# Bias rows gathered by DMA replaced by one-hot products over biases that stay on 99 partitions

## The chip, the core and the metric

The kernel runs on one core of a Trainium2 chip. TensorE (PE) multiplies into eight PSUM banks, VectorE (DVE), ScalarE (ACT) and GpSimd (POOL) compute elementwise, SyncE (SP) issues most transfers, and 16 DMA engines move the data. The metric is the device time of one execution in microseconds. The profile shows one execution; its engine rows start from the beginning of its span.

## What is computed

Two graph layers over 128 nodes of 768 features and 2048 edges, all in float32:

```python
def _L0_gnn_ref(node_features, edge_index, edge_features, ...):
    nodes = node_features @ Wn.T + bn
    edge_proj = edge_features @ We.T + be
    for l in range(L):                       # L = 3
        msgs = nodes[src] + nodes[dst] + edge_proj
        agg = jax.ops.segment_sum(msgs, dst, num_segments=n)
        h = jnp.concatenate([nodes, agg], axis=-1) @ W1[l].T + b1[l]
        h = jax.nn.relu(_layernorm(h, ln_g[l], ln_b[l]))
        nodes = h @ W2[l].T + b2[l] + nodes
    qkv = nodes @ Wqkv.T + bqkv
    ...                                      # attention with 8 heads of 96
    return nodes + (attn @ Wo.T + bo)
h = jnp.maximum(_layernorm(x, axis=-1), 0.0)
x = x + _L0_gnn_ref(h, ...)
h = jnp.maximum(_layernorm(x, axis=-1), 0.0)
x = x + _L1_gnn_ref(h, src, dst, ...)        # attention over edges, no biases
```

The biases b1 (3 x 768), bn (768), b2 (3 x 768), bo (768) and bqkv (2304) are 8448 numbers, 66 rows of 128. They are random here.

## The kernel before

Nodes lie on the 128 partitions of a product's result, features along its columns, in two halves of 384 columns (512 and 256 in the first product of each layer), each half in a PSUM bank of its own. Weights stream in as 28 groups of 1152 KB through a ring of eight slots. Each group is two jobs. Of each job ScalarE makes a high part `w_hi` (L815) and VectorE the rest `w_lo` (L1058), and TensorE runs three passes over three chunks of 128 inputs: high by high (L384), low weights by high activations (L387), high weights by low activations (L395). Semaphores alone order the engines; each engine's program is written out by hand, in one row of work.

At the start SP issues the loads of the indices, of four parts of the edge features, of x and of the first two weight groups. VectorE turns the indices into one-hot columns (L997, L1032), normalises x (L1009 to L1022) and TensorE sums the edge features (L435), transposes the normalised x (L418), counts edges (L557) and begins the node product.

A bias is added on TensorE. It must reach all 128 rows of the result, in about float32 precision, through bf16 operands:

- `bias_sb` holds the 66 rows of 128 on 66 partitions. VectorE splits it into three bf16 parts whose sum is the bias: `bias_p[:, 0..2, :]` (L1003 to L1006).
- SP waits for that (`bias_split`) and for a cleared `brow`, and gathers the parts with nine transfers (L322) into nine partitions of `brow`: partitions 0 to 2 hold the parts of b1 and bn in a row, 32 to 34 those of b2 and bo, 64 to 66 those of bqkv. Only then does SP issue `we_sb` (L325) and the weight groups from the third on (L304 in the loop at L326).
- `pick` has, for each of the three places, a 128 x 128 matrix with ones on these three partitions (L988 to L992). `bias` (L366) multiplies it with the columns of `brow`, one product for a half of up to 512 columns (L374). The first call waits for `pick_ready` and for the nine transfers.

`bias` is called for the nodes' product (`nodes_shift`), for the first product of a layer or of the projections (`first_shift`), for four of the six projections (`project`) and at the output projection (`start_out`). The first call comes behind `turn_counts` (L491 to L499), ahead of the products with the low activations. At the end of each layer two calls of `nodes_shift`, two products of the nodes with the identity (L580) and two calls of `first_shift` follow each other, while VectorE normalises the layer's result (L1009 to L1022) before the transposes at L418. On VectorE the split stands between the one-hot columns of the targets and the statistics of x.

Of the kernel before, what the change touches and what calls it, by code (L numbers as in the profile page):

```python
# [14 lines left out]
D = 768  # L15
# [46 lines left out]

BIAS = {"1": (0, 0), "n": (0, L * D), "2": (32, 0), "o": (32, L * D), "qkv": (64, 0)}
BW = (L + 1) * D
BT = 5 * D + 2 * L * D
BR = BT // 128

def build(nc, x, idx, ef, wstream, we, wo, biases, small_in, out):
    ctx = ExitStack()
    with ctx:  # L70
# [3 lines left out]
        def sem(name):  # L74
            return ctx.enter_context(nc.semaphore(name))
# [67 lines left out]
        for name, width in SMALL.items():  # L143
# [6 lines left out]
        wt2 = small_at["wt"].rearrange("p (t o) -> p t o", t=2)  # L150
        bias_sb = sb("bias_sb", [BR, 128])
        bias_p = sb("bias_p", [BR, 3, 128], BF16)
        bias_r = sb("bias_r", [BR, 2, 128])
        brow = sb("brow", [128, BW], BF16)
        pick = sb("pick", [128, 3, 128], BF16)
        stats = sb("stats", [128, 2, 6])
# [44 lines left out]
            sem, ["in_x", "in_idx", "in_we", "in_wo", "in_small", "in_bias"])  # L201
        in_brow = [sem(f"in_brow{i}") for i in range(3)]
        in_ef = [sem(f"in_ef{i}") for i in range(4)]
# [8 lines left out]
        bias_split = sem("bias_split")  # L212
        brow_zero, pick_ready = sem("brow_zero"), sem("pick_ready")
        ef_psum, count_psum, vlr_psum = sem("ef_psum"), sem("count_psum"), sem("vlr_psum")
# [84 lines left out]
        @block.sync  # L299
        def _(sp):  # L300
            def load(g):
                if g >= SLOTS:
                    sp.wait_ge(lo_ready, 2 * (g - SLOTS) + 2)
                sp.dma_start(ring[:, g % SLOTS, :], wstream[g]).then_inc(in_slot[g % SLOTS], 16)  # L304

            sp.dma_start(idx_sb[:], idx).then_inc(in_idx, 16)
            for i in range(4):
                es = slice(EF_LOADS[i], EF_LOADS[i + 1])
                sp.dma_start(ef_sb[:, es, :], edge_rows(i)).then_inc(in_ef[i], 16)
                if i == 0:  # L310
                    sp.dma_start(x_sb[:], x).then_inc(in_x, 16)
                if i == 2:
                    load(0)
            for g in range(1, G_N):
                load(g)
            sp.wait_ge(bias_split, 1)
            sp.wait_ge(brow_zero, 1)
            r = 0
            for i, rows in enumerate(((L + 1) * C, (L + 1) * C, L * C)):

                for p in range(3):
                    sp.dma_start(brow[32 * i + p:32 * i + p + 1, 0:rows * 128].rearrange("o (r n) -> o r n", n=128),  # L322
                                 bias_p[r:r + rows, p, :]).then_inc(in_brow[i], 16)
                r += rows
            sp.dma_start(we_sb[:], we).then_inc(in_we, 16)  # L325
            for g in range(G_N, GROUPS):  # L326
                load(g)
            for i in range(wo_slots):
                sp.wait_ge(lo_ready, 2 * (GROUPS - SLOTS + i) + 2)
            sp.dma_start(wo_sb[:], wo).then_inc(in_wo, 16)  # L330
            for g in range(NG):
                sp.wait_ge(y_ready, g + 1)
                cs = slice(g * ZG * DH1, (g + 1) * ZG * DH1)
                sp.dma_start(out[:, cs], y[:, cs]).then_inc(stored, 16)
            sp.wait_ge(stored, 16 * NG)
# [3 lines left out]
        def _(pool):  # L339
# [10 lines left out]
            nc.gpsimd.memset(v_src[:], 0.0).then_inc(wbd_zero, 1)  # L350
            nc.gpsimd.memset(w_res[:], 0.0).then_inc(wbd_zero, 1)
            pool.wait_ge(consts, 3)
            nc.gpsimd.tensor_copy(identb[:], ident[:]).then_inc(identb_ready, 1)
# [9 lines left out]
        def _(pe):  # L363
            bias_seen = []

            def bias(bank, name, at, start=False, wide=HF):  # L366

                p, c = BIAS[name]
                if not bias_seen:
                    bias_seen.append(name)  # L370
                    pe.wait_ge(pick_ready, 4)
                    for i in range(3):
                        pe.wait_ge(in_brow[i], 48)
                pe.matmul(bank[:, 0:wide], pick[:, p // 32, :], brow[:, c + at:c + at + wide],  # L374
                          start=start, stop=False)

# [600 lines left out]
        def _(dve):  # L977
# [9 lines left out]

            V.memset(pick[:], 0.0).then_inc(pick_ready, 1)  # L988
            V.memset(brow[:], 0.0).then_inc(brow_zero, 1)
            dve.wait_ge(pick_ready, 1)  # L990
            for i in range(3):
                V.memset(pick[32 * i:32 * i + 3, i, :], 1.0).then_inc(pick_ready, 1)  # L992
            dve.wait_ge(in_idx, 16)
# [7 lines left out]

            dve.wait_ge(in_bias, 16)
            link(V.tensor_copy(bias_p[:, 0, :], bias_sb[:]))  # L1003
            link(V.tensor_tensor(bias_r[:, 0, :], bias_sb[:], bias_p[:, 0, :], ALU.subtract))
            link(V.tensor_copy(bias_p[:, 1, :], bias_r[:, 0, :]))
            V.tensor_tensor(bias_p[:, 2, :], bias_r[:, 0, :], bias_p[:, 1, :], ALU.subtract).then_inc(bias_split, 1)  # L1006

# [336 lines left out]
```

## Time and profile before

| | us |
|---|---|
| median of 3 runs | 154.43 |
| lowest and highest | 154.38, 154.94 |
| the profiled execution | 154.76 |
| its span | 152.6 |

| engine | busy us | share of the span |
|---|---|---|
| PE | 143.7 | 94% |
| PE's weight loads | 130.0 | 85% |
| DVE | 130.1 | 85% |
| ACT | 112.1 | 73% |
| POOL | 3.8 | 3% |

The profiled execution took 2.2 us more than its span, for what lies around the first and the last instruction, and 0.33 us more than the median. A row of the timeline is a start and a length in microseconds, then the engine, the line, the operation and its tiles, and how often it stands there in a row. `[0.35 <-DMA ...]` behind a row is how long the engine was idle before it and what released it. PEld is the weight load of TensorE, SPq the queue of SP. A matmul's length holds its drain, so matmuls in a row overlap by some 0.17 us. A float32 product of 128 columns may be two records. The name `shared` is a buffer that several tiles use in turn: edge features, one-hot columns and others. The tiles `aggT_hi` and `aggT_lo` also hold the transposed activations.

### The profile page before, as it was taken

The page shows a single profiled execution, that of the slowest core. Times are in us where ns is not written, and L with a number is a line of the kernel's source. Part 1 is how long each engine was busy: PE and PEld are TensorE (multiplying, and loading weights), DVE is VectorE, ACT ScalarE, POOL GpSimd, SP SyncE. Part 2 cuts the span into 40 slices and gives each one's busy share as a digit, 9 for nine tenths or more (in the row PEclk, how much of TensorE's full clock was granted, in tenths as well). Part 3 has the DMA queues.
Part 4 walks back from the last instruction along what each step waited for, and adds up shares of the span by engine and source line. Part 5 has one row for each costly group of instructions (what it writes and reads, how often), then busy time and mean ns, then how long its engine had stood idle before and what let it go on. Part 6 is the DMA issues. An engine that isn't in the chain of part 4 may idle for free.

```text
span 152.6 us, 2616 instructions
## 1 busy us (share of the span) xinstructions
PE 143.7 (94%) x956; PEld 130.0 (85%) x959; DVE 130.1 (85%) x226; ACT 112.1 (73%) x210; POOL 3.8 (3%) x16
## 2 busy tenths in 40 slices
PE   6989999999999999999999999999999999989980
PEld 6878889899869898869989877999999999969870
DVE  6986697899889889989979989979795997877584
ACT  3059525897788799879699759689679697638971
POOL 6000300000000000000000000000000000000000
PEclk9999999999999999999999999999999999999998
DMA  4999899999999999995896994096000000000002
GB/s 138 389 424 384 255 425 420 430 425 423 420 425 418 420 423 420 423 384 161 312 353 225 314 413 171 0 343 277 0 4 2 0 0 0 4 0 0 0 0 103
DMA packets 5857, 37.12 MB, mean 243 GB/s; under 512 B 1044, under 2 KB 1622, under 8 KB 2390
## 3 DMA queue, kind: packets, MB, share of 16 engines
q1 hardware_dynamic: 5625, 36.77, 61.1%
q10 hardware_dynamic: 221, 0.20, 0.4%
q8 instruction: 7, 0.11, 0.3%
q14 instruction: 4, 0.03, 0.1%
HBM read 36.52 MB, written 0.39 MB: 242 GB/s over the span
## 4 chain that ended last, share of the span: by engine, by line
PE 72%; DVE 9%; ACT 7%; SPq 4%; DMA 3%; issue 2%; ACTq 0%; DVEq 0%
PE bank L395 19%; PE bank L384 17%; PE bank L387 17%; SPq L322 4%; DMA brow<-bias_p 3%; PE bank L540 3%; PE bank L418 2%; ACT shared L945 2%; DVE shared L997 2%; ACT shared L936 2%; DVE xhat L1022 2%; PE bank L627 2%; PE bank L424 2%; ACT ring L955 2%; PE bank L453 2%
## 5 line engine op out<-in xcount | busy, mean ns | idle before, releaser
L1058 DVE TENSOR_TENSOR w_lo<-ring,w_hi 128x1152 fp32r<-128x1152 f32 (+2 forms) x52 | 69.0, 1352 | 5.6 <-ACT w_hi L815 5.5
L815 ACT CAST w_hi<-ring 128x1152 fp32r<-128x1152 f32 (+2 forms) x52 | 58.8, 1159 | 9.9 <-PE bank L395 5.3
L395 PE MATMUL bank<-w_hi,aggT_lo 128*128 128x384 f32 (+2 forms) x90 | 20.2, 339 | 0.0
L384 PE MATMUL bank<-w_hi,nodesT_hi 128*128 128x384 f32 (+2 forms) x78 | 19.5, 358 | 0.1
L387 PE MATMUL bank<-w_lo,nodesT_hi 128*128 128x384 f32 (+2 forms) x78 | 17.9, 337 | 0.0
L395 PE MATMUL bank<-w_hi,nodesT_lo 128*128 128x384 f32 (+2 forms) x78 | 17.8, 336 | 0.0
L387 PE MATMUL bank<-w_lo,aggT_hi 128*128 128x384 f32 (+2 forms) x72 | 17.5, 342 | 0.0
L384 PE MATMUL bank<-w_hi,aggT_hi 128*128 128x384 f32 (+2 forms) x72 | 16.7, 340 | 0.0
L395 PEld LDWEIGHTS bank<-w_hi,aggT_lo 128*128 128x128 f32 x90 | 15.4, 189 | 0.8
L387 PEld LDWEIGHTS bank<-w_lo,nodesT_hi 128*128 128x128 f32 x78 | 13.3, 189 | 1.0
L384 PEld LDWEIGHTS bank<-w_hi,nodesT_hi 128*128 128x128 f32 x78 | 12.8, 189 | 1.6 <-ACT nodesT_hi L793 0.6
L395 PEld LDWEIGHTS bank<-w_hi,nodesT_lo 128*128 128x128 f32 x78 | 13.5, 189 | 0.7
L387 PEld LDWEIGHTS bank<-w_lo,aggT_hi 128*128 128x128 f32 x72 | 12.3, 189 | 1.0 <-DVE w_lo L1058 0.4
L384 PEld LDWEIGHTS bank<-w_hi,aggT_hi 128*128 128x128 f32 x72 | 12.2, 189 | 0.8
L763 ACT ACTIVATE std<-mv,eps 128x1 f32<-128x1 f32 x5 | 1.5, 294 | 11.5 <-DVE mv L1012 11.5
L435 PE MATMUL bank<-shared 128*128 128x128 f32 x64 | 8.0, 278 | 0.7 <-DMA shared<-ef 0.7
L435 PEld LDWEIGHTS bank<-shared 128*128 128x128 f32 x64 | 7.5, 192 | 0.9 <-issue 0.9
L793 ACT CAST nodesT_hi<-bank 128x384 fp32r<-128x384 f32 x8 | 3.8, 480 | 4.5 <-PE bank L424 4.5
L773 ACT ACTIVATE hT<-bank,small 128x128 f32<-128x128 f32 x18 | 7.0, 480 | 0.0
L406 PE MATMUL bank<-ones 128*128 128x128 bf16 x70 | 5.8, 260 | 1.3 <-POOL ones L342 1.3
L418 PE MATMUL bank<-ident,xhat 128*128 128x128 f32 x30 | 5.9, 290 | 1.1 <-DVE xhat L1022 0.7
L406 PEld LDWEIGHTS bank<-ones 128*128 128x128 bf16 x70 | 5.4, 121 | 1.4 <-POOL ones L342 1.3
(145 smaller groups left out, 225.7 us busy)
## 6 DMA issues: line engine op xcount, KB each, us to landing
ring<-wstream SPq DMA_DIRECT2D x26, 1152.0 KB, 10.1
ring<-wo SPq DMA_DIRECT2D x1, 2304.0 KB, 8.5
shared<-ef SPq DMA_DIRECT2D x4, 512.0 KB, 6.2
we_sb<-we SPq DMA_DIRECT2D x1, 768.0 KB, 5.5
x_sb<-x SPq DMA_DIRECT2D x1, 384.0 KB, 4.8
out<-ring SPq DMA_DIRECT2D x3, 128.0 KB, 1.7
small<-small_in ACTq DMA_DIRECT2D x1, 161.0 KB, 3.9
brow<-bias_p SPq DMA_DIRECT2D x6, 6.0 KB
```

The lines of the kernel that those rows point to most:

```text
L322: sp.dma_start(brow[32 * i + p:32 * i + p + 1, 0:rows * 128].rearrange("o (r n) -> o r n", n=128), bias_p[r:r + rows, p, :]).then_inc(in_b ...
L384: pe.matmul(out, his[i], high_part(j)[:, i, :], start=start and i == 0, stop=False)
L387: pe.matmul(out, his[i], low_part(j)[:, i, :], start=False, stop=False)
L395: mm = pe.matmul(bank[:, 0:width(j)], los[i], high_part(j)[:, i, :], start=False, stop=stop and i == JU - 1)
L406: pe.matmul(banks[bank][:, 0:128], ones[:], ones[:], start=True, stop=True)
L418: mm = pe.transpose(turned(n, c)[1], xhat[:, c * 128:(c + 1) * 128], ident[:])
L435: mm = pe.matmul(banks[k][:, 0:128], ef_sb[:, j, k * 128:(k + 1) * 128], oh_dst[:, j, :], start=j == 0, stop=j == ET - 1)
L540: mm = pe.matmul(banks[AGG_BANKS[l][half]][:, c % HC * 128:(c % HC + 1) * 128], nodes[:, c * 128:(c + 1) * 128], mixT[:], start=True, stop ...
L773: nc.scalar.activation(out[:, c, :], src, ACT.Relu, scale=cols[:, l, c:c + 1], bias=cols[:, L + l, c:c + 1]).then_inc(done, 1)
L793: nc.scalar.copy(nodesT_hi[:, half * HC:(half + 1) * HC, :], bank3(4 + half, HC)).then_inc(nodesT_hi_ready, 1)
L815: nc.scalar.copy(high_part(j), loaded(j)).then_inc(hi_ready, 1)
L1058: V.tensor_tensor(low_part(j), loaded(j), high_part(j).bitcast(F32), ALU.subtract).then_inc(lo_ready, 1)
```

## The change

The biases stay where their load puts them. The host lays them out as 33 rows of 256 (row r holds rows r and 33 + r of the 66) and gives three copies one below the other, 99 partitions in all. VectorE makes, on partitions 0 to 32, the first bf16 part, on 33 to 65 the second and on 66 to 98 the third, all in the one tile `bias_p`, in four instructions over 99 x 256: a cast, and a subtraction that a column `less` of 0 or -1 turns on or off for each partition, twice. GpSimd makes `less` and `pick`, which has, in its column r, ones on partitions r, 33 + r and 66 + r. A product with column r of `pick`, repeated 128 times, as its stationary operand adds up the three parts of one row of 128 biases on all 128 rows of the result. So each call of `bias` is now two, three or four products of 128 columns each. `brow`, its clearing, the nine transfers and SP's two waits are gone, and so are the four clearings and fillings of `pick` on VectorE.

```diff
-BIAS = {"1": (0, 0), "n": (0, L * D), "2": (32, 0), "o": (32, L * D), "qkv": (64, 0)}
+BIAS = {"1": 0, "n": L * D, "2": (L + 1) * D, "o": (2 * L + 1) * D, "qkv": (2 * L + 2) * D}
+BR = (5 * D + 2 * L * D) // 256
+BP = 3 * BR
...
+        bias_sb = sb("bias_sb", [BP, 256])
+        bias_top = sb("bias_top", [BP, 2, 256], BF16)
+        bias_rest = sb("bias_rest", [BP, 256])
+        bias_p = sb("bias_p", [BP, 256], BF16)
+        less = sb("less", [BP, 2])
+        pick = sb("pick", [BP, BR], BF16)
...
-            sp.wait_ge(bias_split, 1)
-            sp.wait_ge(brow_zero, 1)
-            r = 0
-            for i, rows in enumerate(((L + 1) * C, (L + 1) * C, L * C)):
-
-                for p in range(3):
-                    sp.dma_start(brow[32 * i + p:32 * i + p + 1, 0:rows * 128].rearrange("o (r n) -> o r n", n=128),
-                                 bias_p[r:r + rows, p, :]).then_inc(in_brow[i], 16)
-                r += rows
             sp.dma_start(we_sb[:], we).then_inc(in_we, 16)
...
+            nc.gpsimd.memset(less[:], -1.0).then_inc(less_step, 1)
+            pool.wait_ge(less_step, 1)
+            for k in range(2):
+                nc.gpsimd.affine_select(out=less[:, k:k + 1], in_=less[:, k:k + 1], compare_op=ALU.is_ge, fill=0.0,
+                                        base=-BR * (k + 1), pattern=[[0, 1]], channel_multiplier=1).then_inc(pick_ready, 1)
+            nc.gpsimd.memset(pick[:], 0.0).then_inc(pick_step, 1)
+            for k in range(3):
+
+                pool.wait_ge(pick_step, k + 1)
+                nc.gpsimd.affine_select(out=pick[:], in_=pick[:], compare_op=ALU.not_equal, fill=1.0, base=-BR * k,
+                                        pattern=[[-1, BR]], channel_multiplier=1).then_inc(
+                                            pick_step if k < 2 else pick_ready, 1)
...
-                    pe.wait_ge(pick_ready, 4)
-                    for i in range(3):
-                        pe.wait_ge(in_brow[i], 48)
-                pe.matmul(bank[:, 0:wide], pick[:, p // 32, :], brow[:, c + at:c + at + wide],
-                          start=start, stop=False)
+                    pe.wait_ge(pick_ready, 3)
+                    pe.wait_ge(bias_split, 1)
+                for i in range(wide // 128):
+                    half, row = divmod((BIAS[name] + at) // 128 + i, BR)
+                    pe.matmul(bank[:, i * 128:(i + 1) * 128], pick[:, row:row + 1].to_broadcast([BP, 128]),
+                              bias_p[:, half * 128:(half + 1) * 128], start=start and i == 0, stop=False)
...
-            V.memset(pick[:], 0.0).then_inc(pick_ready, 1)
-            V.memset(brow[:], 0.0).then_inc(brow_zero, 1)
-            dve.wait_ge(pick_ready, 1)
-            for i in range(3):
-                V.memset(pick[32 * i:32 * i + 3, i, :], 1.0).then_inc(pick_ready, 1)
...
-            link(V.tensor_copy(bias_p[:, 0, :], bias_sb[:]))
-            link(V.tensor_tensor(bias_r[:, 0, :], bias_sb[:], bias_p[:, 0, :], ALU.subtract))
-            link(V.tensor_copy(bias_p[:, 1, :], bias_r[:, 0, :]))
-            V.tensor_tensor(bias_p[:, 2, :], bias_r[:, 0, :], bias_p[:, 1, :], ALU.subtract).then_inc(bias_split, 1)
+            def split_biases():
+
+                dve.wait_ge(in_bias, 16)
+                dve.wait_ge(pick_ready, 2)
+                source = bias_sb
+                for k in range(2):
+                    link(V.tensor_copy(bias_top[:, k, :], source[:]))
+                    ins = V.scalar_tensor_tensor(out=bias_rest[:] if k == 0 else bias_p[:], in0=bias_top[:, k, :],
+                                                 scalar=less[:, k:k + 1], in1=source[:], op0=ALU.mult, op1=ALU.add)
+                    if k == 0:
+                        link(ins)
+                    source = bias_rest
+                ins.then_inc(bias_split, 1)
```

Line numbers shift by the change: `bias` has its product at L376 after it, and L384, L387, L395 become L386, L389, L397. On TensorE, at the first bias, the order before is

```order
L496 MATMUL bank<-ident,countT 128x128
L497 MATMUL bank<-small 128x24
L499 MATMUL bank<-countT,ones_f 128x128
L374 MATMUL bank<-brow,pick 128x384 x2
L395 MATMUL bank<-w_hi,aggT_lo 128x384 x6
L384 MATMUL bank<-w_hi,aggT_hi 128x384 x3
```

and with the change

```order
L498 MATMUL bank<-ident,countT 128x128
L499 MATMUL bank<-small 128x24
L501 MATMUL bank<-countT,ones_f 128x128
L376 MATMUL bank<-bias_p,pick 128x128 x6
L397 MATMUL bank<-w_hi,aggT_lo 128x384 x6
L386 MATMUL bank<-w_hi,aggT_hi 128x384 x3
```

Two products of 384 columns have become six of 128, in the same place. The same holds for the 13 runs of bias products in the program, nine of six and four of three.

On VectorE the program begins before with

```order
L988 MEMSET pick 128x192
L989 MEMSET brow 128x1536
L992 MEMSET pick 3x128 x3
L995 CAST idxf<-idx_sb 128x32
L997 TENSOR_SCALAR shared<-iota,idxf 128x128 x16
L1003 CAST bias_p<-bias_sb 66x128
L1004 TENSOR_TENSOR bias_r<-bias_sb,bias_p 66x128
L1005 CAST bias_p<-bias_r 66x128
L1006 TENSOR_TENSOR bias_p<-bias_r,bias_p 66x128
L1009 BN_STATS stats<-x_sb 128x6 x2
```

and with the change

```order
L992 CAST idxf<-idx_sb 128x32
L994 TENSOR_SCALAR shared<-iota,idxf 128x128 x16
L1005 CAST bias_top<-bias_sb 99x256
L1006 SCALAR_TENSOR_TENSOR bias_rest<-bias_top,less,bias_sb 99x256
L1005 CAST bias_top<-bias_rest 99x256
L1006 SCALAR_TENSOR_TENSOR bias_p<-bias_top,less,bias_rest 99x256
```

The five clearings and fillings ahead of the indices are gone, and the four instructions of the split have twice the columns.

## Rows read from the trace of the kernel before

**Rows 1.** The page's chain that ended last, by engine.

```profile
PE 72%; DVE 9%; ACT 7%; SPq 4%; DMA 3%; issue 2%; ACTq 0%; DVEq 0%
```

**Rows 2.** List of waits, first 26 us: total us, times, longest us.

```profile
ACT w_hi L815 <- DMA ring<-wstream: 4.4, 2, 3.4
...
PE bank L557 <- DVE shared L1032: 0.3, 1, 0.3
PE bank L418 <- DVE xhat L1022: 0.3, 1, 0.3
```

**Rows 3.** Timeline around the first bias and the edge products: start, length.

```profile
18.61 0.49 PE L499 MATMUL bank<-countT,ones_f 128*128 128x128 f32 x2
...
19.45 0.48 PE L374 MATMUL bank<-brow,pick 128*128 128x384 bf16 x2 [0.35 <-DMA brow<-bias_p]
...
20.83 0.68 PE L384 MATMUL bank<-w_hi,aggT_hi 128*128 128x384 f32 x3
...
21.31 0.17 DVE L1082 COPY w_ft<-bank 64x6 f32<-64x6 f32 x1
...
22.39 0.38 PE L510 MATMUL bank<-ef_sumT,we_sb 128*128 128x128 f32 x2
```

**Rows 4.** Timeline of TensorE's short products and what follows them.

```profile
13.25 1.07 PE L557 MATMUL bank<-shared 128*128 128x128 bf16 x16 [0.27 <-DVE shared L1032]
...
14.15 2.00 PE L435 MATMUL bank<-shared 128*128 128x128 f32 x16
...
15.91 0.77 PE L384 MATMUL bank<-w_hi,aggT_hi 128*128 128x384 f32 x3
...
25.94 0.49 PE L424 MATMUL bank<-ident,nodes 128*128 128x128 f32 x3
...
26.18 0.42 PE L387 MATMUL bank<-w_lo,aggT_hi 128*128 128x384 f32 x1
```

**Rows 5.** Timeline of VectorE from its start, and one wide subtraction.

```profile
1.32 1.34 DVE L989 MEMSET brow<- 128x1536 uint32 x1 [0.27 <-issue]
...
3.31 0.18 DVE L995 CAST idxf<-idx_sb 128x32 f32<-128x32 int32 x1
...
6.67 0.21 DVE L1003 CAST bias_p<-bias_sb 66x128 bf16<-66x128 f32 x1
6.92 0.29 DVE L1004 TENSOR_TENSOR bias_r<-bias_sb,bias_p 66x128 f32<-66x128 f32 x1
...
7.70 1.15 DVE L1009 BATCH_NORM_STATS2 stats<-x_sb 128x6 f32<-128x384 f32 x2
...
17.10 0.55 DVE L1064 TENSOR_TENSOR aggT_lo<-hT,aggT_hi 128x384 fp32r<-128x384 f32 x1
```

**Rows 6.** The load of the indices on SP's queue (L306).

```profile
L306 SPq DMA_DIRECT2D idx_sb<-idx x1: 375/375/375, 0.7 to 0.7; - x1
...
DMA to landing us min/median/max: 2.0/2.0/2.0
```

**Rows 7.** Timeline of SP's queue, the nine transfers.

```profile
7.81 7.08 SPq L322 DMA_DIRECT2D brow<-bias_p  x9
```

**Rows 8.** Busy time by stretch; the last three: granted clock, DMA share, GB/s.

```profile
15.00:16.00 1.00, 1.00 (x12) 1.00 (x11) 1.00 (x2) 0.49 (x1) 0.00 (x0) 1.00 0.33 41
```

**Rows 9.** Timeline of TensorE at one bias of the projections.

```profile
115.40 0.34 PE L374 MATMUL bank<-brow,pick 128*128 128x384 bf16 x1
...
116.10 0.68 PE L387 MATMUL bank<-w_lo,nodesT_hi 128*128 128x384 f32 x3
```

**Rows 10.** Timeline of TensorE at the end of the first layer.

```profile
41.87 1.45 PE L580 MATMUL bank<-nodes,ident 128*128 128x384 f32 x4
...
43.50 0.89 PE L418 MATMUL bank<-ident,xhat 128*128 128x128 f32 x3
```

**Rows 11.** Weight loads of two lines: ns min/median/max, first and last start.

```profile
L540 PEld LDWEIGHTS bank<-mixT,nodes x36: 189/192/192, 29.6 to 79.5; 128*128 128x128 f32 x36
...
L696 PEld LDWEIGHTS bank<-hT,v_src x24: 188/190/191, 138.1 to 141.8; 128*128 128x128 f32 x24
```

More of the change, by code:

```diff
@@ L61 @@
 AGG_BANKS = H_BANKS[1:]
-BIAS = {"1": (0, 0), "n": (0, L * D), "2": (32, 0), "o": (32, L * D), "qkv": (64, 0)}
-BW = (L + 1) * D
-BT = 5 * D + 2 * L * D
-BR = BT // 128
+BIAS = {"1": 0, "n": L * D, "2": (L + 1) * D, "o": (2 * L + 1) * D, "qkv": (2 * L + 2) * D}
+BR = (5 * D + 2 * L * D) // 256
+BP = 3 * BR
 def build(nc, x, idx, ef, wstream, we, wo, biases, small_in, out):
@@ L150, in build @@
         wt2 = small_at["wt"].rearrange("p (t o) -> p t o", t=2)
[L151 to L155, printed above, removed]
+        bias_sb = sb("bias_sb", [BP, 256])
[4 more added lines that the diff above has]
+        pick = sb("pick", [BP, BR], BF16)
         stats = sb("stats", [128, 2, 6])
@@ L201, in build @@
             sem, ["in_x", "in_idx", "in_we", "in_wo", "in_small", "in_bias"])
-        in_brow = [sem(f"in_brow{i}") for i in range(3)]
         in_ef = [sem(f"in_ef{i}") for i in range(4)]
@@ L212, in build @@
         bias_split = sem("bias_split")
-        brow_zero, pick_ready = sem("brow_zero"), sem("pick_ready")
+        pick_step, less_step, pick_ready = sem("pick_step"), sem("less_step"), sem("pick_ready")
         ef_psum, count_psum, vlr_psum = sem("ef_psum"), sem("count_psum"), sem("vlr_psum")
@@ L366, in bias @@
             def bias(bank, name, at, start=False, wide=HF):
-                p, c = BIAS[name]
                 if not bias_seen:
                     bias_seen.append(name)
-                    pe.wait_ge(pick_ready, 4)
-                    for i in range(3):
-                        pe.wait_ge(in_brow[i], 48)
-                pe.matmul(bank[:, 0:wide], pick[:, p // 32, :], brow[:, c + at:c + at + wide],
-                          start=start, stop=False)
+                    pe.wait_ge(pick_ready, 3)
[4 more added lines that the diff above has]
+                              bias_p[:, half * 128:(half + 1) * 128], start=start and i == 0, stop=False)
             def products_hi(bank, j, his, his_ready=None, before=0, start=False, turn=None):
@@ L999, in _ @@
                     ins.then_inc(onehot_f, 1)
-            dve.wait_ge(in_bias, 16)
-            link(V.tensor_copy(bias_p[:, 0, :], bias_sb[:]))
-            link(V.tensor_tensor(bias_r[:, 0, :], bias_sb[:], bias_p[:, 0, :], ALU.subtract))
-            link(V.tensor_copy(bias_p[:, 1, :], bias_r[:, 0, :]))
-            V.tensor_tensor(bias_p[:, 2, :], bias_r[:, 0, :], bias_p[:, 1, :], ALU.subtract).then_inc(bias_split, 1)
+            def split_biases():
[10 more added lines that the diff above has]
+                ins.then_inc(bias_split, 1)
+            split_biases()
             def stats_half(half, src):
@@ L1328 @@
         "wo": a[pre + "Wo"].T.reshape(C, 128, D).transpose(1, 0, 2),
-        "biases": np.concatenate([a[pre + n].reshape(-1) for n in ("b1", "bn", "b2", "bo", "bqkv")]).reshape(BR, 128),
+        "biases": np.tile(np.concatenate([a[pre + n].reshape(-1) for n in ("b1", "bn", "b2", "bo", "bqkv")])
+                          .reshape(2, BR, 128).transpose(1, 0, 2).reshape(BR, 256), (3, 1)),
         "small_in": np.concatenate([
```

## The prediction

> **What bounds the kernel now.** I read the chain of waits first. TensorE holds most of it, with its three lines of split weight products ahead [rows 1], so a microsecond taken off VectorE, ScalarE or a queue counts only where TensorE waits for it. The list of waits in the first 26 us shows where that is [rows 2]: TensorE waits 0.3 us for xhat and 0.3 us for the one-hot columns, while ScalarE's 4.4 us of waiting for the weight stream are its own idle time. Third comes the timeline around the first bias [rows 3]. The last products before it, two of 128 columns in float32, start at 18.61. Such a product takes 0.11 us in a row of them (16 between 14.15 and 15.91, [rows 4]), so the bias could start at 18.83. It starts at 19.45, released by the last transfer into the bias rows. This hole of 0.6 us is the one place where the parts that the change removes lie on the path. Behind it TensorE runs from 19.45 on without a gap that a row shows until the end of the first layer: nine products of 384 columns stand between 20.83 and 22.39, 0.173 us each.
>
> **The wait for the bias rows goes: 0.6 us gained.** The biases are split long before 18.83 (by about 7.7, [rows 5]) and the picking columns are a few small GpSimd instructions, so nothing holds the first bias then. What is late next: the low halves, the mask and the four small copies that the edge products at 22.39 need. The last copy ends at 21.48 (21.31 + 0.17) [rows 3], and the edge products would want to start at 22.39 - 0.62 = 21.77. So 0.3 us is spare there, and I count the whole 0.6. From there everything is paced by TensorE and moves with it.
>
> **VectorE's start: about nothing.** Gone are the clearing of brow (1.34 us) and the small clearings around it; VectorE came to its first useful work, the cast of the indices, at 3.31, without waiting [rows 5]. But the indices land 2.0 us after an issue at 0.73 [rows 6], at 2.73, so no more than 0.5 us of the 2 us is won. Against that the split now works on 256 columns where it had 128. Its four instructions span 1.03 us (6.67 to 7.70). At most all of that doubles, and at least none of it grows. A subtraction took 0.29 us for 128 columns and 0.55 for 384, so 256 should be near 0.42, +0.13 for each of four: +0.5 us. The bias load also grows from 33 to 99 KB. So the statistics of x start at about 7.7 as before, 0.5 late or 0.3 early at the ends. If late, TensorE waits that much longer for xhat; if early, its waits of 0.3 and 0.3 shrink.
>
> **The queue and the stream: nothing.** SP no longer waits for the split, nor spends 7.1 us on nine transfers (7.81 to 14.89) [rows 7]; the load of we and the weight groups from the third on go out at once instead of behind 14.89. In the trace the 16 DMA engines fell to 41 GB/s in one microsecond behind this stall [rows 8]. The stream will close that hole and run 2 to 3 us ahead. I cost this at nothing since TensorE never waits for the stream in these rows; what is given back is ScalarE's idle time [rows 2].
>
> **The products themselves: about 0.55 us lost.** Each bias of 384 columns becomes three products of 128, each with a weight load of its own: 66 products in place of 22 (the six halves of a layer's first products have 512 and 256 columns, four and two pieces). The columns streamed are the same. A run of 16 bf16 products of 128 columns took 0.90 us from 13.25 to the next line at 14.15 [rows 4], 0.056 each at most, so three cost 0.17 where one of 384 columns costs 0.16. What is new is the end of each run. The next weight load, of 128 float32 columns, hid behind 0.16 us of bias and now has 0.05. In front of three products of 384 columns, a bias of 384 costs 0.70 - 0.16 - 3 x 0.173 = 0.02 us more than its columns [rows 9]. Where a short bf16 product stands in front of a float32 one, 0.90 - 16 x 0.0533 = 0.05 us is lost (0.0533 is 128 columns at the level of 2.4 GHz, and the granted clock is 1.00 [rows 8]), and behind a short float32 one 0.77 - 0.68 = 0.09 [rows 3, 4]. I take 0.08 for each run, 0.06 above now. Seven runs lie where TensorE sets the pace: before the first products with the low halves, before layer 0, four single ones in the projections of queries to values, and one at the output projection. 7 x 0.06 = 0.42 us.
>
> **At the ends of the three layers** two runs of six lie beside VectorE's normalisation. The products with the identity start at 41.87 and take 1.28 us (1.45 less a last product's drain of 0.17), the biases behind them 0.32, so they end at 43.47, and xhat lets the transposes start at 43.50 [rows 10]. The cover is used up: 0.03 us is spare. The load ahead of the identity product is exposed by 0.06, and one more short load stands in front of the transposes. I take 0.05 for each layer, 0.15 us.
>
> **The sum**, against the profiled execution with its span of 152.6 and its time of 154.76: -0.60 + 0.42 + 0.15 = -0.03. The median of the runs shown is 154.43, 0.33 below the profiled execution. So I forecast **154.4**, with a range of its own from 153.8 to 155.0 for VectorE's start (-0.3 to +0.5) and for an exposed load of 0.03 to 0.11 in ten runs (-0.3 to +0.5).
>
> **Rival 1, slower: the weight load sets the pace of the short products.** The new stationary operand is one column repeated 128 times by a step of zero, on 99 partitions. For: the transposes of nodes, whose stationary operand is loaded in another form, take 0.24 us for three, 0.08 each [rows 4], though each streams only 128 columns. If the repeated column is loaded in that manner, each product takes 0.08 and not 0.054. The 30 products outside the layers' ends then cost 30 x 0.026 = 0.8 us more, and the 36 at these ends, which have no cover left, up to 0.95: 156.1 in all. It decides from the point where a load takes longer than the 0.053 us of its product. Against: the other product with a repeated column, in float32, has loads of 190 ns where plain ones have 192 [rows 11], so repetition as such costs nothing there. The farthest bound is the float32 pace of 0.11, which would give 66 x 0.056 = 3.7 us, 158. I give this rival 0.18.
>
> The Trainium skill speaks for it: "TensorE: Matmul & The Clock Gate", section Back-to-back issue gap, has a stream of pairs of weight load and product of 128 columns run at about 81 ns each in real kernels. By that figure this estimate would be 66 x 0.027 = 1.8 us above mine. The trace of this case has the 16 bf16 pairs at 56 ns or less, so I follow the trace.
>
> **Rival 2, a little faster: VectorE wins at the start.** If the casts grow little and only the two subtractions do, the split grows by 0.25 us and the start comes 0.5 sooner; TensorE's waits for xhat and the one-hot columns shrink by 0.3. That gives 154.1. Against it stands the larger bias load. I give it 0.12.
>
> **Rival 3, clearly faster: the stream was what mattered.** ScalarE waited up to 3.4 us at one point for a weight group [rows 2]. If what TensorE does in its first 25 us hangs on that by a way that the rows don't show, 2 us or more are won: 152.4. Against it stands that TensorE has no gap between 19.45 and 41. I give it 0.05.
>
> **Rival 4, VectorE late:** the indices land later beside the larger bias load, GpSimd's seven added instructions hold up the split, and the split grows by 0.5 or more. Then TensorE is 0.5 to 0.7 us later at the first transposes, and the forecast becomes 155.0. I give it 0.07; my forecast keeps 0.58.
>
> **How the numbers follow.** A measurement can tell 0.5%, 0.77 us, from no change. Forecast, rival 2 and most of rival 4 lie inside. Rival 3 and the outer edge of the forecast and rival 2 are faster: 0.11. Rival 1 and the upper edges of the forecast and rival 4 are slower: 0.25. That leaves 0.64 for the same. The range reaches from 153.7 to 156.2: it takes in rival 1 by the pace of the transposes, and leaves out rival 3 and the far bound.
>
> **What would show it.** The first bias starts near 18.8 with no transfer behind it; VectorE's statistics of x start within 0.3 us of 7.7; SP issues we right behind the second weight group, and the hole in the stream is closed; a run of six bias products takes 0.33 us and a run of three 0.17; TensorE's groups behind a run are longer by 0.05 to 0.09. The forecast fails if six take 0.5 us or more, if xhat is later by 0.3 us or more, or if TensorE shows a new wait between 19 and 27 us.

## The result: 0.84% slower

| | before | changed |
|---|---|---|
| median, us | 154.41 | 155.56 |
| lowest and highest | 154.37, 154.94 | 155.38, 155.63 |
| profiled execution, span | 154.76, 152.6 | 155.59, 153.9 |

The ratio is 1.0084, with a 95% interval of 1.0064 to 1.0104. The forecast was no change, 154.4. The measured time lies inside the range, on its slower side, but the loss of 1.15 us is real: its interval does not reach 1.

The page of the changed kernel, its first line, TensorE's row and the chain that ended last (beside [rows 1]):

```profile
span 153.9 us, 2703 instructions
...
PE 145.4 (95%) x1003; PEld 132.9 (86%) x1003; DVE 129.0 (84%) x221; ACT 112.0 (73%) x210; POOL 4.9 (3%) x23
...
PE 75%; DVE 12%; ACT 7%; issue 2%; DMA 2%; ACTq 0%; DVEq 0%
```

TensorE still sets the end. VectorE's share of the chain has grown from 9% to 12%, and SP's queue has left it. The list of waits in the first 26 us (beside [rows 2]) tells why:

```profile
DVE idxf L992 <- DMA idx_sb<-idx: 3.3, 1, 3.3
ACT w_hi L817 <- DMA ring<-wstream: 2.3, 1, 2.3
...
PE bank L420 <- DVE xhat L1029: 1.0, 1, 1.0
```

VectorE now waits for the indices, and TensorE waits 1.0 us for xhat where it waited 0.3. The load of the indices (beside [rows 6]):

```profile
L305 SPq DMA_DIRECT2D idx_sb<-idx x1: 373/373/373, 0.8 to 0.8; - x1
...
DMA to landing us min/median/max: 2.5/2.5/2.5
```

VectorE's start in the timeline (beside [rows 5]):

```profile
3.33 0.18 DVE L992 CAST idxf<-idx_sb 128x32 f32<-128x32 int32 x1 [3.33 <-DMA idx_sb<-idx]
3.54 3.42 DVE L994 TENSOR_SCALAR shared<-iota,idxf 128x128 f32<-128x128 bf16 x16
...
6.89 0.28 DVE L1005 CAST bias_top<-bias_sb 99x256 bf16<-99x256 f32 x1
7.20 0.48 DVE L1006 SCALAR_TENSOR_TENSOR bias_rest<-bias_top,less,bias_sb 99x256 f32<-99x256 bf16 x1
...
8.45 1.15 DVE L1016 BATCH_NORM_STATS2 stats<-x_sb 128x6 f32<-128x384 f32 x2
```

The cast of the indices starts at 3.33 against 3.31, although nothing precedes it any more; the sixteen one-hot columns take until 6.89 against 6.67; the split takes 1.56 us against 1.03. The statistics of x start at 8.45 against 7.70, 0.75 late. TensorE at the first bias (beside [rows 3]):

```profile
19.39 0.49 PE L501 MATMUL bank<-countT,ones_f 128*128 128x128 f32 x2
19.72 0.50 PE L376 MATMUL bank<-bias_p,pick 99*128 99x128 bf16 x6
20.03 1.30 PE L397 MATMUL bank<-w_hi,aggT_lo 128*128 128x384 f32 x6
```

The products ahead of the bias come 0.78 late, the wait for the bias rows is gone, and the bias starts 0.27 later than before. One projection's bias (beside [rows 9]), and the microsecond that had the stream's hole (beside [rows 8]):

```profile
116.41 0.34 PE L376 MATMUL bank<-bias_p,pick 99*128 99x128 bf16 x3
...
117.16 0.69 PE L389 MATMUL bank<-w_lo,nodesT_hi 128*128 128x384 f32 x3
```

```profile
15.00:16.00 1.00, 1.00 (x12) 1.00 (x11) 0.89 (x2) 1.00 (x2) 0.00 (x0) 1.00 1.03 419
```

Bias and three products take 0.75 us, 0.05 more than the 0.70 before. The engines move 419 GB/s where they moved 41. The ends of the first two layers, as the start of the bias run there:

```profile
42.06 0.51 PE L376 MATMUL bank<-bias_p,pick 99*128 99x128 bf16 x6
...
66.53 0.51 PE L376 MATMUL bank<-bias_p,pick 99*128 99x128 bf16 x6
```

The layer between them takes 24.47 us. Before, these runs start at 41.53 and 65.88, 24.35 apart:

```profile
41.53 0.50 PE L374 MATMUL bank<-brow,pick 128*128 128x384 bf16 x2
...
65.88 0.50 PE L374 MATMUL bank<-brow,pick 128*128 128x384 bf16 x2
```

So a layer is 0.12 us longer, and the prediction had only 0.05 of it. TensorE has no gap in it that its timeline shows. This is a loss that no step of the prediction names.

### The profile page after: what moved, and what is told of

Its sections match the earlier page's. It is cut to its first block, busy times and chain, and to the rows that moved or that the text cites. A ratio compares the mean times of both kernels' runs of the same rounds, so it can differ in the third digit from the quotient of the medians.

```text
span 153.9 us, 2703 instructions
## 1 busy us (share of the span) xinstructions
PE 145.4 (95%) x1003; PEld 132.9 (86%) x1003; DVE 129.0 (84%) x221; ACT 112.0 (73%) x210; POOL 4.9 (3%) x23
## 4 chain that ended last, share of the span: by engine, by line
PE 75%; DVE 12%; ACT 7%; issue 2%; DMA 2%; ACTq 0%; DVEq 0%
PE bank L397 19%; PE bank L386 18%; PE bank L389 17%; PE bank L542 3%; DVE xhat L1029 3%; PE bank L420 2%; ACT shared L947 2%; DVE shared L994 2%; ACT shared L938 2%; DVE stats L1016 2%; PE bank L629 2%; PE bank L426 2%; DVE shared L1039 2%; DMA idx_sb<-idx 2%; ACT ring L957 2%
## 5 line engine op out<-in xcount | busy, mean ns | idle before, releaser
L397 PE MATMUL bank<-w_hi,aggT_lo 128*128 128x384 f32 (+2 forms) x90 | 20.3, 341 | 0.0
L386 PE MATMUL bank<-w_hi,nodesT_hi 128*128 128x384 f32 (+2 forms) x78 | 19.3, 355 | 0.0
L389 PE MATMUL bank<-w_lo,nodesT_hi 128*128 128x384 f32 (+2 forms) x78 | 17.9, 338 | 0.0
L397 PE MATMUL bank<-w_hi,nodesT_lo 128*128 128x384 f32 (+2 forms) x78 | 17.9, 338 | 0.0
L389 PE MATMUL bank<-w_lo,aggT_hi 128*128 128x384 f32 (+2 forms) x72 | 17.5, 342 | 0.0
L386 PE MATMUL bank<-w_hi,aggT_hi 128*128 128x384 f32 (+2 forms) x72 | 16.8, 342 | 0.0
L397 PEld LDWEIGHTS bank<-w_hi,aggT_lo 128*128 128x128 f32 x90 | 15.4, 188 | 0.8
L389 PEld LDWEIGHTS bank<-w_lo,nodesT_hi 128*128 128x128 f32 x78 | 13.4, 188 | 0.9
L397 PEld LDWEIGHTS bank<-w_hi,nodesT_lo 128*128 128x128 f32 x78 | 13.5, 188 | 0.8
L386 PEld LDWEIGHTS bank<-w_hi,nodesT_hi 128*128 128x128 f32 x78 | 12.6, 189 | 1.5 <-ACT nodesT_hi L795 0.6
L389 PEld LDWEIGHTS bank<-w_lo,aggT_hi 128*128 128x128 f32 x72 | 12.3, 188 | 1.0 <-DVE w_lo L1065 0.3
L386 PEld LDWEIGHTS bank<-w_hi,aggT_hi 128*128 128x128 f32 x72 | 12.3, 188 | 0.8
L408 PE MATMUL bank<-ones 128*128 128x128 bf16 x70 | 6.6, 281 | 1.3 <-POOL ones L332 1.3
L408 PEld LDWEIGHTS bank<-ones 128*128 128x128 bf16 x70 | 6.2, 132 | 1.5 <-POOL ones L332 1.3
```

Source lines behind the costliest of these rows:

```text
L386: pe.matmul(out, his[i], high_part(j)[:, i, :], start=start and i == 0, stop=False)
L389: pe.matmul(out, his[i], low_part(j)[:, i, :], start=False, stop=False)
L397: mm = pe.matmul(bank[:, 0:width(j)], los[i], high_part(j)[:, i, :], start=False, stop=stop and i == JU - 1)
L408: pe.matmul(banks[bank][:, 0:128], ones[:], ones[:], start=True, stop=True)
```

## The experiments

Four questions follow: what the late start costs, what the short products cost alone, why a layer is longer, and whether the stream is worth anything. The median of the kernel before was 154.11 to 154.41 on the chips used, so the ratios to runs of the kernel before on the same chip are compared. On this scale the changed kernel is at 1.0084. Each timeline is that of one execution.

| run | ratio | 95% interval |
|---|---|---|
| late_split | 1.0017 | 1.0001 to 1.0032 |
| bias_load_later | 1.0113 | 1.0088 to 1.0138 |
| before_short | 1.0032 | 1.0016 to 1.0048 |
| before_wide_load | 1.0014 | 0.9994 to 1.0034 |
| same_places | 1.0061 | 1.0045 to 1.0078 |
| stream_held | 1.0084 | 1.0069 to 1.0100 |
| late_both | 1.0098 | 1.0078 to 1.0117 |
| late_both_places | 1.0105 | 1.0080 to 1.0131 |
| before_moved | 1.0026 | 1.0011 to 1.0040 |
| late_split_places | 0.9984 | 0.9969 to 0.9999 |
| late_act_places | 1.0050 | 1.0031 to 1.0070 |
| late_split_128 | 0.9972 | 0.9959 to 0.9985 |

### late_split: the split behind the second one-hot columns

```diff
-            split_biases()
             def stats_half(half, src):
...
             ins.then_inc(onehot_b, 1)
+            split_biases()
```

> The changed kernel with the split of the biases moved on VectorE behind the second set of one-hot columns, nothing else. Theory (VectorE's start is on the path: the split of 1.56 us stands ahead of the statistics of x, and TensorE waits 1.0 us for xhat): the statistics start at 6.9 instead of 8.45, TensorE's transposes at about 10.1 instead of 11.1, its wait for the one-hot columns goes too, and the first bias starts at about 18.5. Time 154.3 to 154.6, 1.0 to 1.2 below the changed kernel's 155.56. Rival (the short products cost the whole 1.15 us, and the start is absorbed later): 155.5 as before.

Measured: 154.49, ratio 1.0017, 0.67% or 1.0 us below the changed kernel. VectorE's timeline:

```profile
3.24 0.20 DVE L992 CAST idxf<-idx_sb 128x32 f32<-128x32 int32 x1 [3.24 <-DMA idx_sb<-idx]
...
7.24 1.16 DVE L1014 BATCH_NORM_STATS2 stats<-x_sb 128x6 f32<-128x384 f32 x2 [0.47 <-DMA x_sb<-x]
```

The statistics start 1.2 us sooner, and would be sooner still had x landed; the first bias starts at 18.91 instead of 19.72. So the split ahead of x's statistics is on the path, and one moved call takes most of the loss back. That does not mean that the change lost 1.0 us here: the kernel before had its split of 1.03 us in the same place. It could hardly move there. The nine transfers hang on the split and take 7.1 us [rows 7], so behind the second one-hot columns (L1032, 10.51 to 13.20) they would end at about 13.20 + 1.03 + 7.1 = 21.3, after the first bias wants to start; this is an estimate, and wasn't run. The freedom to move the split is what the change gives.

### bias_load_later: the bias load behind the load of x

```diff
-            act.dma_start(bias_sb[:], biases).then_inc(in_bias, 16)
...
                     sp.dma_start(x_sb[:], x).then_inc(in_x, 16)
+                    sp.dma_start(bias_sb[:], biases).then_inc(in_bias, 16)
```

> The changed kernel with the bias load issued by SP behind the load of x instead of first on ScalarE's queue. Theory (the larger bias load of 99 KB shares the DMA engines with the indices and makes them land at 3.3 instead of 2.7 us): the indices land at about 2.8, VectorE starts 0.5 us sooner, and 0.4 to 0.5 us come off the time: 155.1. Rival (the later landing of the indices is chance of one execution): the landing and the time stay, 155.5.

Measured: 155.96, ratio 1.0113. Half of the theory held. VectorE's timeline:

```profile
2.81 0.18 DVE L992 CAST idxf<-idx_sb 128x32 f32<-128x32 int32 x1 [2.81 <-DMA idx_sb<-idx]
...
7.90 0.29 DVE L1005 CAST bias_top<-bias_sb 99x256 bf16<-99x256 f32 x1 [1.59 <-DMA bias_sb<-biases]
```

The indices land 2.0 us after their issue again, and VectorE starts 0.5 sooner. But behind x the biases themselves come too late, VectorE waits 1.59 us for them, and the statistics start at 9.48. So the load at the head does hold up the indices, and the new order costs three times what it gains, since the split still stands ahead of x's statistics.

### before_wide_load: the load's size alone

The kernel before with its bias load padded from 66 rows of 512 bytes to 99 rows of 1 KB; it uses the same part.

> The kernel before with the bias load padded from 66 rows of 512 bytes to 99 rows of 1 KB, of which it uses the same part. Theory: the indices land 2.4 to 2.6 us after their issue instead of 2.0, at about 3.3, where VectorE's clearings end as well, so the time stays within 0.2 us, 154.5. Rival (landing is chance): 2.0 again.

Measured: 154.29, ratio 1.0014, no difference that the interval shows. The load of the indices there:

```profile
DMA to landing us min/median/max: 2.4/2.4/2.4
```

2.4 instead of 2.0 us by the shape of the other load alone (its rows and its bytes both grew), and no cost, since VectorE's clearings last until 3.28 anyway. In the changed kernel this cover is gone: what VectorE saved in clearings it spends waiting.

This profile shows something else, in TensorE's timeline:

```profile
18.64 0.49 PE L499 MATMUL bank<-countT,ones_f 128*128 128x128 f32 x2
18.97 0.49 PE L374 MATMUL bank<-brow,pick 128*128 128x384 bf16 x2
```

The bias starts 0.33 us behind the start of the products ahead of it, the same distance as in the changed kernel, and no wait for the nine transfers is listed. In before_moved below it is 18.64 and 18.96, in before_short 18.65 and 19.20. So the hole of 0.84 - 0.33 = 0.5 us in [rows 3] was that of one execution; three other kernels with the same nine transfers have 0, 0 and 0.2.

### before_short: the short products alone

```diff
-                pe.matmul(bank[:, 0:wide], pick[:, p // 32, :], brow[:, c + at:c + at + wide],
-                          start=start, stop=False)
+                for i in range(wide // 128):
+                    pe.matmul(bank[:, i * 128:(i + 1) * 128], pick[:, p // 32, :],
+                              brow[:, c + at + i * 128:c + at + (i + 1) * 128], start=start and i == 0, stop=False)
```

> The kernel before, with each bias product cut into products of 128 columns (66 in place of 22), from the same bias rows. It measures the short products alone. Theory (an exposed weight load of 0.06 us at seven runs, and almost nothing at the layers' ends): +0.4 to +0.6 us, 154.9. Rival (the products carry the whole loss): +1.15 us, 155.5. The time of the steady products between 45 and 65 us shows whether their pitch differs from one program to the next without any change in them.

Measured: 154.69 against 154.15, ratio 1.0032, 0.5 us (0.25 to 0.74 by the interval). At one projection of this kernel:

```profile
115.40 0.34 PE L375 MATMUL bank<-brow,pick 128*128 128x128 bf16 x3
...
116.15 0.70 PE L388 MATMUL bank<-w_lo,nodesT_hi 128*128 128x384 f32 x3
```

Again 0.75 us for a bias and three products. The 66 weight loads and products of the changed kernel are as long as these, with their repeated column and 99 partitions (first the changed kernel, then before_short; ns, min/median/max):

```profile
L376 PEld LDWEIGHTS bank<-bias_p,pick x66: 95/98/101, 19.6 to 127.0; 99*128 99x128 bf16 x66
```

```profile
L375 PEld LDWEIGHTS bank<-brow,pick x66: 95/98/103, 19.2 to 125.9; 128*128 128x128 bf16 x66
```

The layer between the bias runs at 41.39 and 65.76 takes 24.37 us here. So the short products do not make the changed kernel's layers longer.

### same_places: an unused tile that puts the later tiles back

The bias tiles are smaller after the change, so every tile allocated behind them, from the statistics over xhat and nodes to the split activations, lies 5504 bytes lower in each partition.

```diff
+        unused = sb("unused", [128, 1376])
         stats = sb("stats", [128, 2, 6])
```

> The changed kernel with an unused tile of 5504 bytes per partition behind the bias tiles, so that every later tile (statistics, xhat, nodes, the split activations) lies where it lay before the change. The changed kernel's layers take 24.47 us from the first bias of one layer's end to that of the next, 24.35 before and 24.37 with short products in the kernel before. Theory: the products of the activations' tiles pay for their new addresses; the layer returns to 24.36 and the time falls by 0.4 to 155.1. Rival (the longer layer comes from the stream running ahead, or from the program itself): 24.47 and 155.5.

Measured: 155.02, ratio 1.0061, 0.23% below the changed kernel; the two intervals overlap, so it is the timeline that decides. The bias runs at the ends of the first two layers:

```profile
41.74 0.51 PE L377 MATMUL bank<-bias_p,pick 99*128 99x128 bf16 x6
...
66.11 0.51 PE L377 MATMUL bank<-bias_p,pick 99*128 99x128 bf16 x6
```

24.37 us, as in the kernel before with short products. Nothing but the tiles' addresses was changed.

### before_moved: the kernel before with the tiles moved down

The converse: `brow` and `pick` are allocated last, with 1408 unused bytes in their place, so that the same tiles lie where the changed kernel has them.

> The kernel before with its two large bias tiles (brow and pick) placed at the end of SBUF, so that every tile from the statistics on lies 5504 bytes lower, where the changed kernel has it. The instructions are the same. Theory (the addresses make the layers longer, as the return to 24.37 us with the unused tile showed): layers of 24.47 instead of 24.36, and a time of 154.5, 0.25% above the kernel before. Rival (the addresses matter only together with the new kernel's tiles): 24.36 and no difference.

Measured: 154.54 against 154.21, ratio 1.0026. The same two places:

```profile
41.15 0.50 PE L375 MATMUL bank<-brow,pick 128*128 128x384 bf16 x2
...
65.61 0.50 PE L375 MATMUL bank<-brow,pick 128*128 128x384 bf16 x2
```

24.46 us, and here the interval of the time excludes 1 as well. The two runs agree from both sides: 0.1 us in each layer, and about 0.25% of the time, hangs on where the tiles lie. All profiles bear it out. The six kernels whose later tiles lie where the change puts them have 24.45 to 24.49 us in both of these layers, the eight others 24.34 to 24.39, whatever their loads and their order on VectorE. One of the eight, before_wide_load, has those tiles 512 bytes higher than the kernel before, and its layers are not longer: it takes more than any shift. No single wait makes the difference; it is spread over many products. In the layer from the first to the second of these places, the twelve of 384 columns with the low activations (L395 of the kernel before) last 338 ns each in before_moved and in the changed kernel, 335 and 334 in the kernel before and in same_places. Which tile of them it is, and why its place matters, wasn't tried; in before_moved `brow` and `pick` themselves lie elsewhere too.

### stream_held: SP held as the nine transfers held it

```diff
+            sp.wait_ge(count_psum, 1)
             sp.dma_start(we_sb[:], we).then_inc(in_we, 16)
```

> The changed kernel with SP held, before the load of we and the weight groups from the third on, until the edge counts are done (about 15 us), as the nine transfers held it. Theory of the prediction (the earlier stream is worth nothing): the time stays within 0.2 us of the changed kernel, 155.5, and ScalarE waits 3 us for the third group again. Rival (the stream running ahead helps by 0.5 us or more, and hides a larger loss): 156.1 or more. Second rival (the stream running ahead is what makes the layers 0.11 us longer): layers of 24.36 and 155.2.

Measured: 155.43, ratio 1.0084, that of the changed kernel. From its list of waits:

```profile
ACT w_hi L818 <- DMA ring<-wstream: 4.2, 2, 3.9
```

ScalarE waits up to 3.9 us for a weight group again, where the changed kernel has 2.3, and the time does not move. The earlier stream is worth nothing that these intervals (0.2% each way) can show, and it has nothing to do with the longer layers, which are 24.47 us here too.

### late_both and late_both_places: the bias load behind the third part of the edge features

Late split, with the bias load on SP's queue behind the third part of the edge features; the second run has the unused tile as well.

> The changed kernel with the split behind the second one-hot columns and the bias load issued by SP behind the third part of the edge features, so that neither stands ahead of what TensorE needs first. Theory: the indices land at 2.8, x at 6.4 and the second part of the edge features at 7.9 to 8.1 (8.6 in the run with the late split alone), and the first bias starts at about 18.5 instead of 18.9: 154.0 to 154.2, no slower than the kernel before at 154.15. Rival (the landings of x and of the edge features are chance and not shifted by the bias load): 154.5 as with the late split alone.

> The run before with the unused tile as well. Theory: another 0.4 us less, 153.7, faster than the kernel before. Rival (addresses don't matter): equal to the run without it, 154.1.

Measured: 155.70 and 155.58, ratios 1.0098 and 1.0105. Both theories of a gain fell. The timelines of VectorE and TensorE in late_both:

```profile
7.43 1.16 DVE L1014 BATCH_NORM_STATS2 stats<-x_sb 128x6 f32<-128x384 f32 x2 [1.04 <-DMA x_sb<-x]
```

```profile
14.87 2.02 PE L438 MATMUL bank<-shared 128*128 128x128 f32 x16 [0.61 <-DMA shared<-ef]
```

The indices land early, but x lands at 7.4, later than in the changed kernel (5.0 us after an issue at 1.71), and the last part of the edge features holds TensorE. Both were to come sooner. What else came to the head of the queues stands in the lists of transfers, first the changed kernel, then late_both:

```profile
small<-small_in ACTq DMA_DIRECT2D x1, 161.0 KB, 4.3
```

```profile
small<-small_in ACTq DMA_DIRECT2D x1, 161.0 KB, 2.5
```

With the bias load gone from ScalarE's queue, the 161 KB behind it are issued first and land 2.5 us after their issue instead of 4.3. The four kernels without the bias load at the head have this load in 2.3 to 2.5 us and x 5.5 to 5.7 us after its issue; the changed kernel, same_places and stream_held have 4.3 to 4.5 and 4.9 to 5.0. So a likely cause is that these 161 KB now come ahead of x. It isn't shown: late_split and before_wide_load have x late too (5.5 and 5.3) with the bias load in its old place, and the load of `small` was never moved. The gain of the unused tile is hidden here by such differences in the landings: the layers are 24.47 us without it and 24.37 with it, but the two times don't show it.

### late_split_places: the late split with the unused tile

> The late split with the unused tile. Theory (the two effects add): 1.0017 of the late split less 0.0024 of the places, 0.999 of the kernel before, layers of 24.37 and the first bias at 18.9. Rival (they overlap): 1.0017.

Measured: 153.94 against 154.21, ratio 0.9984, interval 0.9969 to 0.9999. That the two effects add fits: 1.0017 less 0.0024 would be 0.9993, inside the interval. That they overlap (1.0017) does not. This kernel is no slower than the one before; that it is faster hangs on the edge of the interval.

### late_act_places: the bias load issued by ScalarE at 6.6 us

```diff
             act.wait_ge(onehot_f, 4)
+            act.dma_start(bias_sb[:], biases).then_inc(in_bias, 16)
             std_of(0)
```

> The late split with the unused tile, and the bias load issued by ScalarE at about 6.8 us, when the one-hot columns are done, instead of first. On SP's queue the load of 99 rows spread the landings of all that came behind it over 2 us; on ScalarE's queue it stands ahead of nothing. Theory: the indices land at 2.8, x at 6.4 and the second part of the edge features at 7.9, the first bias starts at about 18.5, and the time is 0.9965 to 0.998 of the kernel before. Rival (any load of 99 rows spreads the landings behind it, whatever its queue): the last part of the edge features lands after 13.6, TensorE waits for it, and the time is 1.002 or more.

Measured: 155.04, ratio 1.0050; the rival held, with a wait of TensorE for the edge features and a ratio above 1.002. VectorE's timeline:

```profile
13.94 0.29 DVE L1006 CAST bias_top<-bias_sb 99x256 bf16<-99x256 f32 x1 [1.20 <-DMA bias_sb<-biases]
```

Issued at 6.60 into a busy stream, the 99 KB landed at 13.94, 7.3 us later. The split waited 1.20 us, and stood ahead of VectorE's first low parts of the weights. TensorE also waited 0.8 us for edge features. As in late_both, `small` lands early (2.4 us) and x late (5.6). Of the four places that were tried for this load, the head of ScalarE's queue is the best.

### late_split_128: the load padded to 128 rows

late_split_places with 128 rows of 1 KB loaded, of which 99 are used.

> The late split with the unused tile, and the bias load padded from 99 to 128 rows of 1 KB. The loads of 128 rows of edge features and x may be shared out more evenly over the 16 DMA engines than one of 99 rows. Theory: with an even share the 128 KB hold up the indices no longer than the 99 KB did, they land 2.3 to 2.4 us after their issue or sooner, x lands within 6.9, and the time is 0.998 of the kernel before, or 0.2 us less. Rival (only the number of bytes counts): the indices land 0.1 to 0.2 us later than with 99 rows, 2.5 to 2.6 us after their issue, and the time is 0.999 to 1.000.

Measured: 153.88 against 154.26, ratio 0.9972, interval 0.9959 to 0.9985. The landing of the indices, VectorE's start and the first bias:

```profile
DMA to landing us min/median/max: 2.1/2.1/2.1
```

```profile
2.92 0.18 DVE L993 CAST idxf<-idx_sb 128x32 f32<-128x32 int32 x1 [2.92 <-DMA idx_sb<-idx]
```

```profile
18.08 0.50 PE L377 MATMUL bank<-bias_p,pick 99*128 99x128 bf16 x6
```

More bytes, and the indices land sooner: 2.1 us after their issue in this profile, against 2.4 to 2.5 in all six with 99 rows at the head. The rival of the mere number of bytes falls. The Trainium skill has a rule that bears on it, in "DMA: Bandwidth & Descriptors", section Why a DMA increments its semaphore by 16 and not by 1: a transfer is shared among the largest number of engines, 16 at most, that divides its rows, which makes 11 for 99 rows and 16 for 128. By that rule, as an estimate, eleven engines carry 9 KB each in the one case and sixteen carry 8 KB in the other. The landing goes the way of it, but no run here shows the engines one by one, and an eighth more per engine is little for a delay that falls from 0.4 us to almost none; the cause is open. This version beats both kernels, by 0.28% and by about 1.1%. What the 29 rows of padding give is not clear of noise: its interval overlaps that of late_split_places.

## Why the prediction was wrong

Two terms of its sum were off and a third was not in it, and each made the changed kernel look faster than it is.

**VectorE's start** is the step that failed: "The statistics of x start at about 7.7 as before". They started at 8.45, and at 8.27 and 8.26 in same_places and stream_held; TensorE's transposes behind them started 0.75 late, and 0.56 and 0.55. The prediction had named xhat late by 0.3 us or more as a sign of its failing. Its terms were nearly all there. The split was sized at +0.5 and measured +0.53. The clearings were to give back up to 0.5, from a landing of the indices at 2.73. But the larger bias load, which the step names without a price, moved that landing to 3.3, and the gain was gone; before_wide_load shows the same delay by the load alone. The one-hot columns took 0.2 us longer in this execution (3.42 against 3.23; 3.29 in late_split), which wasn't separated. Rival 4 had this mechanism, at 155.0 and with a chance of 0.07; only GpSimd did not hold up the split, which starts at 6.89 without a wait. The step cost about 0.6 us where the sum has nothing.

**The wait for the bias rows** was mis-sized: "I count the whole 0.6". The hole was that of one execution. Three profiles with the same nine transfers have 0 to 0.2 us there, and even in the profiled execution only 0.5 could be won, since a bias starts 0.33 us behind the start of the products before it, and not 0.22. The sum then counts it twice: it takes 0.6 off the profiled execution and another 0.33 for that execution's place above the median, of which the hole may be the larger part. Set against the median, the gain to count was 0.1 to 0.2.

**The addresses** are a term that the sum did not have. The diff shows a smaller set of tiles, and nothing in the trace before tells what a tile's place costs. same_places and before_moved put it at 0.23% and 0.26%, about 0.4 us.

**The short products** were right in their sum: 0.55 forecast, 0.5 measured by before_short. Between neighbouring bias runs at the projections and behind them, before_short is 0.05 to 0.08 us longer than the kernel before, where 0.06 was reckoned. The ends of the layers cost about 0.02 each (layers of 24.37 against 24.35) where 0.05 was reckoned.

**The queue and the stream** were right at nothing, which stream_held shows. Rival 3 falls with it. **Rival 1** falls by the weight loads, 98 ns with the repeated column as with the plain one of before_short, and by the six products that take 0.31 us from 19.72 to 20.03. The 81 ns that the Trainium skill gives in "TensorE: Matmul & The Clock Gate", section Back-to-back issue gap, would have made that 0.49 by estimate; here the measurement decides.

The sum by what was measured: 0.4 us for the first bias (its start is 18.96 to 19.45, mean 19.15, in four profiles with the old gather, and 19.50 to 19.72, mean 19.58, in three with the changed start), 0.5 for the products, 0.4 for the places, 1.3 in all. The ratio gives 1.3 us of 154.4. The first term is the late start less the wait that went, 0.6 less 0.2. Each term has an uncertainty of 0.2 us or so, so that the sum meets the ratio this closely is in part luck.

## What to carry to other kernels

A transfer and some clearings that are taken away at a kernel's start give only what lies behind them: look at when the next input lands, and what the new layout adds to the loads ahead of it. Before a wait is counted as a gain, see whether a second profile has it. Put work that is needed late (the split of the biases) behind work that is needed first, even where it looks short. And when a change frees on-chip memory, keep the later tiles where they were, or time the kernel with both placements, before judging the change by a few tenths of a per cent.

## What the runs showed of the hardware that was not expected

- The place of the tiles in SBUF moved the time of a layer, in which TensorE has no gap that its timeline shows, by 0.4%: 24.36 us became 24.47 with the same instructions, and back, in two pairs of programs, and all 14 profiles fall into these two groups.
- 99 rows of 1 KB at the head of the queues held up a 16 KB transfer beside them: it landed 2.4 to 2.5 us after its issue in six profiles. With 66 rows of 512 bytes it took 1.9 to 2.0, with no bias load there 2.0 to 2.2, and with 128 rows of 1 KB 2.1.
- A load of 99 KB that was issued into a full stream took 7.3 us to land (late_act_places); one of 128 KB at the head of the queues took 2.3 (late_split_128).
- A wait for nine small transfers held TensorE for 0.5 us in one profile and not at all in two others of kernels with the same transfers.
